# The copy of dt*x into PSUM in step 15 of ScalarE's order, and GpSimd's products at states 0, 6, 8 and 10

**Profiler page.** The page is one execution under the profiler, slowest core; times in us unless marked ns, Lnnn a source line. Parts: engine busy times, 40 slices in busy tenths (PEclk is TensorE's granted clock), DMA queues, the critical chain, the costliest instruction groups (busy, mean ns, idle before and its releaser), DMA issues. The chain is left out here.

```text
span 16489.2 us, 151533 instructions
## 1 busy us (share of the span) xinstructions
PE 14324.9 (87%) x30720; PEld 5799.1 (35%) x30720; DVE 14790.3 (90%) x13024; ACT 11509.3 (70%) x18891; POOL 14793.6 (90%) x6275
## 2 busy tenths in 40 slices
PE   6888989888888888888888888888888888888888
PEld 2333333333333333333333333333333333333333
DVE  6999989999899998999899998999989999888888
ACT  5777767677677667776677776777767677677776
POOL 5999989999899888999899998999989999899998
PEclk9999999999999999999999999999999999999999
DMA  3444444444444444444444444444444444444444
GB/s 131 155 156 157 157 149 158 155 157 154 152 154 156 158 152 155 155 156 163 147 155 156 157 162 147 155 159 157 159 145 158 159 154 160 147 154 157 152 150 136
DMA packets 739078, 2537.58 MB, mean 154 GB/s; under 512 B 77240, under 2 KB 78016, under 8 KB 721728
## 3 DMA queue, kind: packets, MB, share of 16 engines
q1 hardware_dynamic: 738112, 2527.45, 45.7%
HBM read 2376.15 MB, written 150.99 MB: 153 GB/s over the span
## 5 line engine op out<-in xcount | busy, mean ns | idle before, releaser
L1151 DVE TENSOR_TENSOR_SCAN RING<-DA,HS,RING 128x512 f32<-128x512 f32 x8192 | 9944.3, 1263 | 1154.8 <-ACT DA L777 1152.2
L1462 POOL TENSOR_TENSOR RING<-RING,CS 128x1024 f32<-128x1024 f32 x4096 | 9614.3, 2363 | 1443.8 <-DVE RING L1151 1329.1
L388 PE MATMUL YP<-RING,EYE 128*128 128x512 f32 x16384 | 8230.8, 637 | 1603.3 <-POOL RING L1462 1262.9
L777 ACT ACTIVATE DA<-ITEM,AN 128x512 f32<-128x512 f32 x8192 | 5498.6, 684 | 2993.1 <-DVE RING L1151 2974.8
L388 PEld LDWEIGHTS YP<-RING,EYE 128*128 128x128 f32 x16384 | 3169.6, 200 | 6213.3 <-issue 4035.6
L1130 DVE TENSOR_TENSOR RING<-DTP,BS 128x1024 f32<-128x1024 f32 x3072 | 3682.4, 1204 | 303.7 <-ACT DTP L847 295.9
L1449 POOL TENSOR_TENSOR RING<-ITEM,BS 128x1024 f32<-128x1024 f32 x1024 | 2419.9, 2363 | 0.1
L388 PE MATMUL FL<-XN,WC 128*128 128x512 f32 x4096 | 1922.0, 613 | 9.7 <-ACT XN L866 4.6
L388 PEld LDWEIGHTS FL<-XN,WC 128*128 128x128 f32 x4096 | 823.5, 201 | 1084.8 <-issue 1075.5
L847 ACT ACTIVATE DTP<-ITEM 128x1024 f32<-128x1024 f32 x256 | 263.1, 1028 | 1180.2 <-POOL ITEM L1480 1177.6
L388 PE MATMUL FL<-LS,WP 128*128 128x512 f32 x2048 | 987.6, 606 | 42.7 <-DVE XR L1181 36.6
(11 more groups left out here) (125 smaller groups left out, 10763.6 us busy)
## 6 DMA issues: line engine op xcount, KB each, us to landing
BS<-bc_rows SPq DMA_DIRECT2D x2048, 512.0 KB, 4.9
CS<-bc_rows SPq DMA_DIRECT2D x2048, 512.0 KB, 3.6
XR<-in_x SPq DMA_DIRECT2D x128, 1024.0 KB, 7.5
x_slices<-XR SPq DMA_DIRECT2D x64, 1024.0 KB, 8.3
XR<-x_slices SPq DMA_DIRECT2D x64, 1024.0 KB, 7.7
out<-XR SPq DMA_DIRECT2D x64, 1024.0 KB, 8.5
XR<-in_wqkv SPq DMA_DIRECT2D x24, 1024.0 KB, 7.8
bc_rows<-ROWS SPq DMA_DIRECT2D x256, 64.0 KB, 4.6
```

The costliest lines, as they stand in the source:

```text
L388: return pe.matmul(*a, **k)
L777: act.activation(DA[:, h, :], DT[:, i % 2, h, :], ACT.Exp, scale=AN[:, h, s:s + 1]).then_inc(dA_ready, 1)
L1151: dve.tensor_tensor_scan(H[:, slot(n), h, :], DA[:, h, :], U[:, slot(n), h, :], HS[:, i % ITEMS, h, s:s + 1], ALU.mult, ALU.add).then_inc( ...
L1462: pool.tensor_tensor(G[:, slot(n)], H[:, slot(n)], CS[:, s % C_ROWS, :].unsqueeze(1).broadcast_to([P, NH, T]), ALU.mult).then_inc(g_ready, 1)
```

**Old kernel.**

- time, median of 3 runs: 16507.46 us (16484.04 to 16516.45)
- the profiled execution, its time and span: 16491.02 us, 16489.2 us
- TensorE matmul busy: 14324.9 us (87%)
- VectorE busy: 14790.3 us (90%)
- GpSimd busy: 14793.6 us (90%)
- ScalarE busy: 11509.3 us (70%)

**Task.**

```python
dt = softplus(einsum('blr,er->ble', dt, dt_proj_w) + dt_proj_b)
A = -exp(A_log)                                  # 256 channels x 16 states
def step(h, inp):
    dt_t, B_t, C_t, x_t = inp
    dA = exp(dt_t[:, :, None] * A)
    h = dA * h + (dt_t * x_t)[:, :, None] * B_t[:, None, :]
    y = einsum('bds,bs->bd', h, C_t)
    return (h, y)
...
y = ys + xc * D_param
y = y * silu(z)
out = einsum('bld,od->blo', y, out_proj_w)
```

**Patch.** ScalarE's copy of the next window's dt*x stands in step 15 of every window, and no longer in step 13 (14 in a tile's last window and in the first of a new image). GpSimd's four products are those of states 0, 6, 8 and 10, and no longer 1, 7, 8 and 10; GpSimd makes each three steps ahead, so the next window's state 0 in step 13. VectorE makes those of 1 and 7. Its product for the next window in step 15 is gone, and its first one, of state 1, stands in step 0.

```diff
-POOL_U = (1, 7, 8, 10)
+POOL_U = (0, 6, 8, 10)
-AHEAD = ((2,), (3,), (), (4,), (5, 6,), (), (), (9,), (), (11,), (12,), (13,), (14,), (15,), (), (16,))
-AHEAD_LATE = ((2,), (3,), (), (4,), (5,), (6,), (), (9,), (), (11,), (12,), (13,), (14,), (15,), (), (16,))
+AHEAD = ((1,), (2,), (3,), (4,), (5, 7,), (), (), (9,), (), (11,), (12,), (13,), (14,), (15,), (), ())
+AHEAD_LATE = ((1,), (2,), (3,), (4,), (5,), (7,), (), (9,), (), (11,), (12,), (13,), (14,), (15,), (), ())
...
-                        if s == 13 + d:
-                            dtx_copy(tile, w + 1)
+                    if front and s == 15:
+                        dtx_copy(tile, w + 1)
...
-            def make_ahead(tile, n, d, first=False, front=True):
+            def make_ahead(tile, n, d, first=False):
...
-                    if front or m < NS:
-                        make_u(tile, n - s + m, first=first)
+                    make_u(tile, n - s + m, first=first)
...
             first_front(0, 0)
-            make_u(0, 0, first=True)
```

More of the change, by code:

```diff
@@ L1209, in window @@
                     n = w * NS + s
-                    make_ahead(tile, n, d, first=first, front=front)
+                    make_ahead(tile, n, d, first=first)
                     scan(tile, n, first=first)
```

**Outcome.** The kernel now needs 2.6% less time.

The kernel after takes 16082.92 us (median of 4 runs, 16063.88 to 16090.54) against 16510.03 us of the kernel before, measured beside it: a ratio of 0.9742 with a 95% interval of 0.9726 to 0.9759. It is 427 us faster.

A forecast was written before the change was run, and what follows sets the result against it. VectorE and GpSimd, each busy about 14,790 of 16,489 us, bound the kernel by taking turns. Gains of 2.3 + 1.2 + 2.4 + 4, about 10 us a tile, some 640 over 64 tiles, minus a little, gave 15,900 us, between 15,660 and 16,250.

The forecast's parts named there:

- The mechanism: Before the next dA, ScalarE's copy waits for dt*x; moved later, VectorE scans states 14 and 15 meanwhile, resuming 3.5 to 5.6 us earlier per window.
- The sum over the windows: Over a tile's four windows, gains of 2.3 + 1.2 + 2.4 + 4, about 10 us of 252, some 640 us over 64 tiles.
- Its 4 us: Last term of the tile's sum, the fourth window's gain; the idle time at the third window's end was 5.59 us.
- GpSimd must follow: GpSimd has little idle time in the second and third window, so the count is about 10 us a tile.
- The cost feared: GpSimd's state 0 product, ahead of a product with C, delays each window's first scan 1 us: 256 us, 16,760 us; slower 0.06.
- The 1.2 us: At each window boundary, about 1.2 us off VectorE's earlier resumption, for one product moved past the next window's first scan.

**Why the prediction was right in its direction and too high in its size.**

The prediction was 15,900 us in a range of 15,660 to 16,250, and 16,083 us was measured: 427 us gained where 610 were forecast. The program runs 256 windows of 16 steps, four to a tile; the gate named below is VectorE's product, in step 2 of a window, that reads TensorE's sum over the 16 states of the window before.

**The mechanism was right.** It said that ScalarE's order puts the copy of dt*x ahead of the next dA, so that VectorE's scan waits until GpSimd has made dt*x, and that two more states can be scanned in that time. With the copy moved alone, and GpSimd's products left where they were, the kernel took 16085.09 us, ratio 0.9757, which is the whole gain; with the copy back in its old place and the products moved it took 16456.75 us, ratio 0.9986. The main cause of the faster time is the copy's place in ScalarE's order. The Trainium skill, page "PSUM — Partial Sum Buffer", section "Engine vs sequencer instructions", says that the queues of ScalarE, VectorE and GpSimd are strictly first in, first out. The trace agrees: before, ScalarE stood 4.44 us at that copy, and the next dA ran right behind it. With the copy two steps later, the scan of state 14 that this dA feeds had no idle time before it in any first, second or third window, where it had 3.3, 3.9 and 3.9 us in the mean.

**The sum over the windows was mis-sized.** The prediction counted 2.3, 1.2, 2.4 and 4 us for the four windows of a tile, about 10 us. Measured by the mean distance from one dt*x to the next, the windows became -0.1, 0.4, 1.4 and 4.7 us shorter, 6.4 in all. The fourth gave more than was counted. Its 4 us came from a single wait of 5.6 us, where that wait was 3.9 us in the mean of the 64 third windows, so that this term came near is in part luck. The other three together gave 1.7 of 5.9 us.

**The step that failed** is "GpSimd must follow", with the idle time of GpSimd as its only bound. It left out the gate. VectorE's saved time let it arrive there earlier, but the gate waits for TensorE's sum over the last window. The last matmuls of that sum follow GpSimd's last product and, in TensorE's order, 16 matmuls of the next convolution. In a first window the last of its matmuls started 14.7 us after TensorE had taken up the product that GpSimd made just ahead of dt*x, against 14.5 before the change. The wait at the gate rose from 63 to 473 us and took back about half of the 879 us that VectorE no longer waited for dA and the copy. With three of four convolution taps left out, that wait fell to 42 us and the time to 15911.61 us, 150 to 170 us less, while the same cut in the kernel before gave 41 us. Between the two kernels so cut the change is worth 530 us, so the gate held about 100 of the 183 us that were missing. The first windows show it best. The stretch from dt*x to the gate took 17.0 us in the mean before, 17.1 after and 14.9 with the taps left out, and the one from the gate to the next dt*x 39.7 to 39.8 in all three.

**Much of the rest is held by GpSimd's own order.** In a second window GpSimd makes 24 products with 2.31 us from start to start and the normalisation with 4.50, 59.9 us in all; the usual second window took 61.2 us (median) before, 60.3 us after the change, and 60.2 us with the taps left out. When one of its products was cut to 8 of 512 columns, 1.95 us a window, the kernel took 15637.83 us: some 450 of the 499 us cut came back. The first windows became 1.9 us shorter by this too: the stretch from the gate to the next dt*x, in which the cut product stands, fell from 39.7 to 37.6 us. When a product of VectorE was cut in step 10, about 1 us a window, the kernel took 16063.78 us, not to be told from the change as it stands, and VectorE's idle time before scans grew by 230 us. Both engines are 92% busy, but of these two cuts only GpSimd's came back in the time. In the third windows the taps gave 0.3 us and GpSimd's product 1.4.

**The cost feared was small.** The prediction named GpSimd's product of state 0 as the new wait and, at worst, as the way to 16,760 us. Scans waited 30.4 us in all for GpSimd's products with B, that one among them. Nor did the swap of products show in the time on top of the copy's move: the ratio was 0.9742 with it and 0.9757 without, and the intervals overlap. The 1.2 us that the prediction took off each window for a product moved past the first scan are not seen as a cost either.

What stays open is how much GpSimd holds of the fourth window. With its product cut, that window became 1.2 us shorter, although VectorE never waited at the gate there: 2.7 us less from the gate to the next dt*x, where the cut stands, and 1.5 us more from dt*x to the gate. No run here shows why the one took back about half of the other.

**What to carry to other kernels.**

An instruction that waits for a slow engine's product can hold up everything behind it in its queue, so try it later: here the copy, moved one or two steps later and nothing else, gained 2.4%, though its first reader then waited 513 us for it in all in place of 296, and which engine made which product hardly mattered. Before adding up removed waits, follow the freed engine to its next meeting point with the others and take the latest arrival there, window by window, since the windows of a loop differ. Two engines with the same busy share need not bound alike; cut a little work from each and see which cut comes back in the time.

**What the runs showed of the hardware.**

Near the start of a first window of the kernel after, TensorE waited 5.12 us for GpSimd. Its next four matmuls, at 4891.84, took 3.58 us to the start of the one behind them, where the four at 4906.57 took 1.72 us. The rows below give three stretches around them: start and end, length, the busy time of TensorE's matmuls, its weight loads, VectorE, ScalarE and GpSimd, then the granted clock, the DMA share and GB/s. The granted clock was 0.50 in the stretch of those four, which is the level of 1.2 GHz, and 0.94 behind it.

```profile
4885.00:4891.80 6.80, 1.72 (x4) 0.41 (x3) 6.80 (x7) 2.65 (x6) 6.66 (x4) 0.89 0.47 157
4891.80:4895.40 3.60, 3.56 (x4) 1.51 (x5) 2.50 (x3) 2.02 (x4) 3.47 (x2) 0.50 0.00 0
4895.40:4910.00 14.60, 14.60 (x33) 6.31 (x32) 12.15 (x11) 7.98 (x15) 14.60 (x7) 0.94 0.59 186
```

This slow start is part of the 14.7 us to the gate's sum. With three of the four convolution taps left out the mean granted clock of the span was 0.917, against 0.947. TensorE's matmuls were then busy for 84% of the span in place of 88, and one of the sum's took 654 ns in the mean in place of 632, so part of what the missing matmuls save is lost again.

A product of GpSimd is recorded with 2.36 us, but six of them in a row took 13.87 us, 2.31 each. The Trainium skill, page "Perfetto Trace Analysis", section "GPSIMD Engine Instruction", advises timing GpSimd by start-to-start spacing and not by the recorded duration. The trace agrees: with 2.31 us the second window's sum comes to 59.9 us, with 2.36 it would exceed the 60.3 us that the window took.
